# A four-layer adapter chain: the contraction index numbered as (block, chunk, neighbour) instead of (row, chunk)

### Which function is being tuned?

```python
# x: (8, 128, 512); mask: (8, 512, 512) int32; ids: one per batch
x = x + (x @ base_weight.T + base_bias + (x @ A[id0].T) @ B[id0].T)   # layer 0, rank 16
x = x + x @ W1[id1].T                                                 # layer 1, 8 weights
x = x + x @ W2[id2].T                                                 # layer 2, 16 weights
x = x + (x @ W3.T + b3 + coeff * (x @ (2 * mask - 1)))                # layer 3
```

### What was edited?

For the weights of layers 1 and 2 from batch 1 on, chunk c now holds, in partition 32q + j, the feature 128q + 32c + j: the strip on partition group q is unchanged, and the transpose of chunk c reads 32 neighbours in it. Everywhere else a chunk is a run of 128 neighbouring columns, which TensorE's transposes read. From batch 1 on, the activations behind layers 0 and 1 are written in the order (c, q, j), so that `x_turn` gets the numbering of the adapter weights from neighbouring columns too; layers 0 and 3, and batch 0, contract in the natural order. The mask is loaded by chunks of 128 rows. The layers' numbers of instructions, their order and their waits are as before.

```diff
--- before.py
+++ after.py
@@ -71,7 +71,7 @@
         w1_lo = sb("w1_lo", [P, C, D], F32R)
         w2_hi = sb("w2_hi", [P, C, D], F32R)
         w2_lo = sb("w2_lo", [P, C, D], F32R)
-        mask_raw = sb("mask_raw", [P, C * D], I32)
+        mask_raw = sb("mask_raw", [P, C, D], I32)
         sign = sb("sign", [P, C, D], F32R)
 
         a_raw = sb("a_raw", [R, D])
@@ -192,6 +192,16 @@
 
             return ps_wt[1][:].rearrange("p c o -> p (c o)") if isinstance(b, int) and b == 2 else ps_20[:]
 
+        def features(t):
+
+            return t.rearrange("p (q c j) -> p q c j", c=C, j=Q)
+
+        def stored(l, b):
+
+            if l in (1, 2) and not (isinstance(b, int) and b == 0):
+                return x_n[l][:].rearrange("p (c q j) -> p q c j", c=C, j=Q)
+            return features(x_n[l][:])
+
         def as_loaded(raw):
             return raw[:].rearrange("p k j -> p (k j)").rearrange("p (n i) -> p n i", i=D)
 
@@ -239,7 +249,7 @@
 
             def load_mask(b):
                 before(sp, sign_ok, b)
-                sp.dma_start(mask_raw[:], mask[bass.ds(b, 1)].rearrange("a (p c) o -> (a p) (c o)", c=C)).then_inc(mask_ld, 16)
+                sp.dma_start(mask_raw[:], mask[bass.ds(b, 1)].rearrange("a (c p) o -> (a p) c o", c=C)).then_inc(mask_ld, 16)
 
             def store_y(b):
                 sp.wait_ge(y_bias_ok, b + 1)
@@ -402,12 +412,12 @@
             def x1_out(b):
                 act.wait_ge(mm[0], b + 1)
                 before(act, x_ok[2], b)
-                nc.scalar.activation(x_n[1][:], layer0_bank(b), ACT.Copy).then_inc(x_ok[1], 1)
+                nc.scalar.activation(stored(1, b), features(layer0_bank(b)), ACT.Copy).then_inc(x_ok[1], 1)
 
             def signs(b):
                 act.wait_ge(mask_ld, 16 * (b + 1))
                 before(act, mm_sign, b)
-                nc.scalar.activation(sign[:].rearrange("p c o -> p (c o)"), mask_raw[:], ACT.Copy,
+                nc.scalar.activation(sign[:], mask_raw[:], ACT.Copy,
                                      scale=2.0, bias=-1.0).then_inc(sign_ok, 1)
 
             def scale_diff(b):
@@ -518,7 +528,7 @@
                 before(dve, used, 2 * (b - 1))
                 for c in chunks:
                     nc.vector.transpose(dst[:, c, :].rearrange("p (k j) -> p k j", j=Q),
-                                        raw[:].rearrange("p k (j c) -> p c k j", c=C)[:, c]).then_inc(tp, 1)
+                                        raw[:].rearrange("p k (c j) -> p c k j", c=C)[:, c]).then_inc(tp, 1)
 
             def w1_turn(b, chunks=range(C)):
                 w_turn(w1_t, w1_raw, b, w1_ld, w1_lo_ok, w1_tp, chunks)
@@ -560,11 +570,11 @@
             def x2_out(b):
                 before(dve, x_ok[3], b)
                 dve.wait_ge(mm[1], b + 1)
-                nc.vector.tensor_tensor(x_n[2][:], ps_31[:], x_n[1][:], ALU.add).then_inc(x_ok[2], 1)
+                nc.vector.tensor_tensor(stored(2, b), features(ps_31[:]), stored(1, b), ALU.add).then_inc(x_ok[2], 1)
 
             def x3_out(b):
                 dve.wait_ge(mm[2], b + 1)
-                nc.vector.tensor_tensor(x_n[3][:], ps_20[:], x_n[2][:], ALU.add).then_inc(x_ok[3], 1)
+                nc.vector.tensor_tensor(stored(3, b), features(ps_20[:]), stored(2, b), ALU.add).then_inc(x_ok[3], 1)
 
             def y_out(b):
                 dve.wait_ge(diff_ok, b + 1)
@@ -673,7 +683,7 @@
                     before(pe, unit_lo, unit_after(n + k))
                     bank = unit_bank(n + k)
                     for c in range(C):
-                        last = nc.tensor.transpose(bank[:, c, :], raw[:, k, c:D:C], ident[:])
+                        last = nc.tensor.transpose(bank[:, c, :], raw[:, k, c * P:(c + 1) * P], ident[:])
                     last.then_inc(unit_tp, 1)
 
             def x_turn(l, b):
@@ -688,7 +698,7 @@
                 if l == 0 and isinstance(b, int) and b == 1:
                     pe.wait_ge(x_lo_ok[0], 1)
                 for c in range(C):
-                    last = nc.tensor.transpose(ps_xt[1 - l % 2][:, c, :], x_n[rows][:, c:D:C], ident[:])
+                    last = nc.tensor.transpose(ps_xt[1 - l % 2][:, c, :], x_n[rows][:, c * P:(c + 1) * P], ident[:])
                 last.then_inc(x_tp[l], 1)
 
             def a_turn(b):
@@ -696,7 +706,7 @@
                 if isinstance(b, int):
                     pe.wait_ge(a_ld, 16 * (b + 1))
                 for c in range(C):
-                    last = nc.tensor.transpose(ps_at[:, c, :], a_raw[:, c:D:C], ident[0:R, 0:R])
+                    last = nc.tensor.transpose(ps_at[:, c, :], a_raw[:, c * P:(c + 1) * P], ident[0:R, 0:R])
                 last.then_inc(a_tp, 1)
 
             def products(dst, x, hi, lo, chunks=range(C), closes=True):
```

### What did one profiled run look like?

How to read it: one execution, slowest core, us unless ns; L and a number is a source line. 1 busy time by engine, 2 the same in 40 slices (tenths; PEclk the granted TensorE clock), 3 DMA queues, 4 the chain that set the end, 5 groups by cost and what they waited for, 6 DMA issues and landing times.

```text
span 175.8 us, 2641 instructions
## 1 busy us (share of the span) xinstructions
PE 155.5 (88%) x768; PEld 128.0 (73%) x768; DVE 145.0 (82%) x173; ACT 88.7 (50%) x126; POOL 62.2 (35%) x43
## 2 busy tenths in 40 slices
PE   6899999789989899692999999679998929999994
PEld 6687888578867588581788878568786818888773
DVE  0575876989979998989988999999999999946232
ACT  2547345477477458643209571932548332085420
POOL 5400003421886489208302066020872083043020
PEclk9999999999999999998589999978999985899999
DMA  5786499999999497999908993089944930017003
GB/s 164 243 294 194 157 208 320 233 313 261 302 203 244 160 226 229 222 223 392 201 3 201 360 241 63 0 185 355 251 74 108 290 140 0 0 42 260 0 0 119
DMA packets 37102, 32.89 MB, mean 187 GB/s; under 512 B 2214, under 2 KB 31910, under 8 KB 36070
## 3 DMA queue, kind: packets, MB, share of 16 engines
q1 hardware_dynamic: 36880, 32.51, 70.9%
q0 software_dynamic: 144, 0.27, 0.5%
q10 hardware_dynamic: 70, 0.00, 0.0%
HBM read 30.68 MB, written 2.10 MB: 186 GB/s over the span
## 4 chain that ended last, share of the span: by engine, by line
DVE 42%; PE 31%; issue 9%; DMA 8%; SPq 5%; ACT 3%; DVEq 0%; POOL 0%; ACTq 0%; POOLq 0%
DVE w_t L520 20%; PE ps_sign L713 6%; DVE w_lo L533 5%; PE ps L713 5%; DVE x_lo L513 5%; PE ps L705 4%; DVE b_stack L552 4%; PE ps L707 4%; PE ps L706 4%; PE ps_xt L691 3%; DMA w_raw<-in_L_cond_weight_dram 3%; DMA base_raw<-_L_cond_base_weight_dram 3%; DMA b_stack<-bias_lo 2%; DVE x_n L563 2%; DVE w_lo L508 2%
## 5 line engine op out<-in xcount | busy, mean ns | idle before, releaser
L320 POOL TENSOR_TENSOR w_lo<-w_t,w_hi 128x1024 fp32r<-128x1024 f32 x18 | 46.7, 2612 | 42.3 <-ACT w_hi L379 42.3
L520 DVE STREAM_TRANSPOSE w_t<-w_raw 128x512 f32<-128x512 f32 x56 | 57.1, 1077 | 1.2 <-DMA w_raw<-in_L_cond_weight_dram 1.1
L371 ACT ACTIVATE x_hi<-ps_xt 128x512 fp32r<-128x512 f32 x32 | 19.1, 596 | 37.9 <-PE ps_xt L691 37.8
L379 ACT ACTIVATE w_hi<-w_t 128x1024 fp32r<-128x1024 f32 x28 | 28.8, 1054 | 12.3 <-DVE w_t L520 12.3
L513 DVE TENSOR_TENSOR x_lo<-ps_xt,x_hi 128x512 fp32r<-128x512 f32 x32 | 21.8, 680 | 13.8 <-ACT x_hi L371 13.5
L705 PE MATMUL ps<-w_hi,x_hi 128*128 128x512 f32 (+1 forms) x64 | 26.6, 415 | 5.6 <-DVE y_n L573 5.1
L707 PE MATMUL ps<-w_hi,x_lo 128*128 128x512 f32 (+1 forms) x64 | 25.2, 393 | 0.0
L706 PE MATMUL ps<-w_lo,x_hi 128*128 128x512 f32 (+1 forms) x64 | 25.1, 392 | 0.0
L330 POOL TENSOR_TENSOR y_n<-y_n,bias 128x512 f32<-128x512 f32 x7 | 9.0, 1292 | 41.3 <-DVE y_n L573 41.3
L691 PEld LDWEIGHTS ps_xt<-ident,x_n 128*128 128x128 f32 x128 | 20.5, 208 | 3.8 <-DVE x_n L567 1.5
L691 PE MATMUL ps_xt<-ident,x_n 128*128 128x128 f32 x128 | 22.9, 306 | 0.3 <-DVE x_n L563 0.2
(11 more groups left out here) (88 smaller groups left out, 237.4 us busy)
## 6 DMA issues: line engine op xcount, KB each, us to landing
w_raw<-in_L_cond_weight_dram SPq DMA_DIRECT2D x64, 256.0 KB, 4.7
mask_raw<-in_mask_Bx4096x_ik_dram SPq DMA_DIRECT2D x8, 1024.0 KB, 7.1
x_n<-in_x_dram SPq DMA_DIRECT2D x8, 256.0 KB, 5.3
out_dram<-y_n SPq DMA_DIRECT2D x7, 256.0 KB, 4.4
base_raw<-_L_cond_base_weight_dram SPq DMA_DIRECT2D x4, 256.0 KB, 4.6
w_raw<-in_L_cond_W_dram SPq DMA_DIRECT2D x4, 256.0 KB, 5.5
b_raw<-in_L_cond_lora_B_w_dram SPq DMA_DIRECT2D x24, 32.0 KB, 3.3
a_raw<-in_L_cond_lora_A_w_dram SPq DMA_DIRECT2D x8, 32.0 KB, 4.3
```

Source lines behind the costliest of these rows:

```text
L320: nc.gpsimd.tensor_tensor(lo[:, a:e], t_[:, a:e], hi[:, a:e].bitcast(F32), ALU.subtract).then_inc(lo_ok, 1)
L371: nc.scalar.activation(x_hi[spare(l, b)][:], ps_xt[1 - l % 2][:], ACT.Copy).then_inc(x_hi_ok[l], 1)
L379: nc.scalar.activation(dst[:, a:e], src[:, a:e], ACT.Copy).then_inc(ok, 1)
L520: nc.vector.transpose(dst[:, c, :].rearrange("p (k j) -> p k j", j=Q), raw[:].rearrange("p k (j c) -> p c k j", c=C)[:, c]).then_inc(tp, 1)
```

### How long did it take before?

| | before |
|---|---|
| median of three runs | 178.06 us |
| profiled execution: time / span | 177.64 us / 175.8 us |
| TensorE busy (matmul) | 155.5 us (88%) |
| VectorE busy | 145.0 us (82%) |
| ScalarE / GpSimd busy | 88.7 us / 62.2 us |
| granted TensorE clock, mean | 0.951 |
| mask load, 1,024 KB | 7.1 us to landing (median of 8) |
| adapter weights, 256 KB a piece | 4.7 us to landing (median of 64) |

### What was expected?

The prediction took VectorE to bound the kernel, with TensorE next. Shorter weight transposes would take 13 us off the chain, of which 10 us would remain, giving 168 us, with a range of 162 to 179.5 us.

### Did it help?

The kernel now needs 10.7% less time.

The kernel after takes 161.58 us (median of 10 runs, 158.0 to 170.66) against 177.91 us (10 runs of the kernel before); the ratio is 0.8926, with a 95% interval of 0.8872 to 0.898. The ratio is of the fast runs alone, the medians are of all ten: 0.8926 x 177.91 is 158.8 us. The profiled execution took 160.37 us, with a span of 158.5 us (175.8 before) and a mean granted clock of 0.989 (0.951 before).

The account below looks back on a forecast made before the run.

Parts of the forecast that it names:

- VectorE bounds the kernel: VectorE holds 42% of the chain of waits; the adapter weights' block transposes hold 20% of the span, about 35 us.
- The stride makes the transpose slow: VectorE's 56 weight transposes: reading 32 neighbours instead of every fourth float, each falls from 1,077 to about 680 ns.
- The doubt: Against the stride: the small b_t transpose reads runs of 16, scatters its writes, and also takes 1,075 ns.
- TensorE's loads gain some 10 ns each at most: TensorE's weight loads: 208 ns strided against 203 ns for contiguous weights, so little gain from neighbouring columns.
- 13 us come off the chain: Shorter weight transposes free 22 us of VectorE and 35 x 0.37 = 13 us of the chain of waits.
- TensorE takes over as the limit: TensorE, at 31% of the chain, is the next limit and has less to hide behind once VectorE is faster.
- The term for the transposes: VectorE's weight transposes: 13 us off the chain of waits.
- the terms behind it: TensorE has less to hide behind, and the tail and the start stay, so 10 us of the 13 remain.
- The discount of 3 us: Whole kernel: of 13 us off the chain only 10 remain, given TensorE as next limit and unchanged start and tail.
- Mask in rows of 2 KB, adds in runs of 32, as the way to a slower kernel: Transposes stay at 1,077 ns, mask packets lengthen loads, adds grow 100 ns: 182 us; slower by over 2% had chance 0.09.

### Why the prediction had the right cause and too small a gain

The main cause of the outcome (177.91 to 161.58 us) is VectorE's block transposes of the adapter weights: reading 32 neighbours instead of every fourth float, each fell from 1,077 to 678 ns. That edit alone, in the kernel before, gave 160.19 us and a ratio of 0.9051; the whole change without it gave 176.19 us and 0.9946.

- *VectorE bounds the kernel, and the transposes are 20% of the chain.* Right. After the change they are 5% and VectorE 12% of it.
- *The stride makes the transpose slow; about 680 ns after.* Right: 678 ns. The doubt was that b_t, the small transpose of the low-rank weights, took as long with other strides. Its own strided writes were the reason: with neighbouring writes it took 693 ns.
- *TensorE's loads gain some 10 ns each at most, because strided loads took 208 ns and contiguous ones 203.* Wrong in size: they fell to 144 ns. The contiguous loads taken for the comparison were those of the products, ahead of matmuls over 512 columns; these stayed near 190 ns after the change, while a contiguous load ahead of a transpose takes 144 ns. Why the two kinds differ no run tells. It mattered little for the end: with TensorE's transposes strided again, the kernel took 161.08 us and the ratio was 0.9023 instead of 0.8926, with overlapping intervals.
- *13 us come off the chain, and 10 of them remain, because TensorE takes over as the limit and the start and the tail stay.* This is the step that failed: 17.3 us came off the span, and at 161.58 us the time fell 0.4 us below the range of 162 to 179.5. The term for the transposes came out near 12 us; the terms behind it were wrong. The tail did not stay but shortened by 3.2 us, and TensorE, once it was the limit, took back 0.6 us and not 3. The stretches below are told by the start of TensorE's product with the low-rank rows, which comes once a batch.

**The start**, up to batch 4's product, shortened by 2.4 us (83.0 to 80.6). 28 of the 56 transposes ran there, which frees 28 x 0.399 = 11.2 us of VectorE, but most of it was given back: VectorE stood idle for weights that had not landed for 7.6 us in the kernel after, nearly all of it in this stretch, as in these two rows of its timeline (start us, us, line, operation, idle before and what ended it):

```profile
67.85 2.49 DVE L530 STREAM_TRANSPOSE w_t<-w_raw 128x512 f32<-128x512 f32 x4 [4.91 <-DMA w_raw<-in_L_cond_weight_dram]
...
75.85 2.49 DVE L530 STREAM_TRANSPOSE w_t<-w_raw 128x512 f32<-128x512 f32 x4 [1.98 <-DMA w_raw<-in_L_cond_weight_dram]
```

**The three steps** from batch 4's product to batch 7's shortened by 11.7 us (61.7 to 50.0). Their 24 transposes give 24 x 0.399 = 9.6 us. So the transposes gave 2.4 + 9.6 = 12.0 us, close to the 13 us that the prediction took from the chain, but in part by luck: of the chain's 35 us of transposes 19 lay ahead of batch 4, where little came of them, and only 16 in the three steps, where 24 x 1.077 = 25.8 us of them ran. The chain's share was too high a measure for the start and too low a one for the steps.

A second part of the 11.7 us is VectorE's subtractions of the rests, which ran beside those of GpSimd to a different extent. In the second step VectorE's two subtractions of a layer-2 weight took 6.36 us from 103.04 us on in the kernel before and 4.57 us after. In the third they took 4.57 us in both, and it was the low-rank subtraction that was stretched before, to 2.45 us instead of 0.68, beside GpSimd's pair from 141.42 us on. In the first it went the other way: 4.10 us before and 6.32 after. Over the three steps these subtractions (layer-2 and low-rank) took 18.8 us before and 17.5 after, so 1.3 us came from there. (Timelines of VectorE and of GpSimd, kernel before, and one row of VectorE in the kernel after, L543.)

```profile
83.01 4.10 DVE L533 TENSOR_TENSOR w_lo<-w_t,w_hi 128x1024 fp32r<-128x1024 f32 x2
...
92.72 0.69 DVE L513 TENSOR_TENSOR x_lo<-ps_xt,x_hi 128x512 fp32r<-128x512 f32 x1 [0.91 <-ACT x_hi L371]
...
95.87 0.69 DVE L513 TENSOR_TENSOR x_lo<-ps_xt,x_hi 128x512 fp32r<-128x512 f32 x1 [0.25 <-ACT x_hi L371]
...
123.87 4.57 DVE L533 TENSOR_TENSOR w_lo<-w_t,w_hi 128x1024 fp32r<-128x1024 f32 x2
...
141.86 2.45 DVE L552 TENSOR_TENSOR b_stack<-b_t,b_stack 32x512 fp32r<-32x512 f32 x1
```

```profile
102.60 5.72 POOL L320 TENSOR_TENSOR w_lo<-w_t,w_hi 128x1024 fp32r<-128x1024 f32 x2 [7.15 <-ACT w_hi L379]
...
123.86 6.84 POOL L320 TENSOR_TENSOR w_lo<-w_t,w_hi 128x1024 fp32r<-128x1024 f32 x2 [7.20 <-ACT w_hi L379]
...
141.42 5.11 POOL L320 TENSOR_TENSOR w_lo<-w_t,w_hi 128x1024 fp32r<-128x1024 f32 x2 [5.69 <-ACT w_hi L379]
```

```profile
80.58 6.32 DVE L543 TENSOR_TENSOR w_lo<-w_t,w_hi 128x1024 fp32r<-128x1024 f32 x2
```

That GpSimd's work is what stretches them is read from the overlap, and no run took it away.

A third part is TensorE's clock. Before, TensorE stood still for 3.16 us until 83.04 us, waiting for VectorE's subtractions of the low-rank part, and the next 5 us ran at a granted clock of 0.50 (1.2 GHz); the same happened at 144.7 us. The windows of the kernel before, and the one of the kernel after around the same product (stretch, length, busy us of PE, PEld, DVE, ACT and POOL with counts, granted clock, DMA share, GB/s):

```profile
80.00:83.00 3.00, 0.00 (x0) 0.00 (x0) 2.92 (x4) 0.67 (x1) 3.00 (x2) 0.92 0.98 391
83.00:88.00 5.00, 4.96 (x14) 4.02 (x15) 4.95 (x4) 1.19 (x2) 1.89 (x1) 0.50 1.15 202
...
140.00:144.60 4.60, 1.53 (x8) 0.92 (x6) 4.54 (x5) 2.17 (x3) 3.18 (x2) 0.93 0.45 189
144.60:149.80 5.20, 5.12 (x14) 4.18 (x15) 5.14 (x5) 1.20 (x2) 1.93 (x1) 0.50 0.00 0
```

```profile
80.00:85.00 5.00, 4.40 (x21) 3.70 (x22) 4.94 (x4) 1.73 (x3) 5.00 (x2) 1.00 1.10 360
```

After, the wait ahead of that product in the same place is 0.72 us, and the clock there stays at 1.00. (The kernel after has a low stretch of its own earlier, 0.66 from 70 to 75 us, behind the first of the two waits for weights above.) The stretch at 83 us cost VectorE some 1.2 us: from 83.0 to 95.2 us the chain runs over TensorE, and VectorE waited 0.91 and 0.25 us for x from it. That the step was no longer than its neighbours (20.1 us against 20.8) is due to its shorter subtractions, 4.10 us.

Together VectorE lost 9.6 + 1.3 + 1.2 = 12.1 us in the three steps, by its timeline 12.3 (from 83.01 to 144.66 us before, from 80.58 to 129.93 after); 11.7 came off the steps, because TensorE became the limit in the last two.

**The tail**, behind batch 7's product, shortened by 3.2 us (31.1 to 27.9). Nearly all of it lies in the first stretch, up to a group of twelve matmuls that starts at 153.54 us before and at 136.39 us after. There the chain runs over TensorE in both kernels, and the 30 matmuls that the record holds took 8.86 us at a mean clock of 0.65 before and 5.67 us at 1.00 after:

```profile
144.68:153.54 8.86, 8.86 (x30) 7.25 (x31) 8.72 (x7) 1.20 (x2) 1.85 (x1) 0.65 0.00 0
153.54:175.80 22.26, 19.46 (x101) 15.97 (x99) 8.71 (x13) 9.74 (x11) 4.98 (x3) 1.00 0.23 83
```

```profile
130.72:136.39 5.67, 5.67 (x30) 4.75 (x29) 5.64 (x6) 1.72 (x3) 5.67 (x2) 1.00 0.02 7
```

8.86 x 0.65 is 5.8 us, so the clock accounts for this difference. But the clock alone would not have brought it: with the weight transposes strided again, and all else as in the kernel after, TensorE had 1.00 behind batch 7's product and the tail still took 174.7 - 144.5 = 30.2 us, since the chain then ran over VectorE's subtractions and transposes until 154.9 us. It took the full clock and the short transposes together.

- *TensorE takes over as the limit.* Right in kind: the last two steps became 16.2 us with TensorE busy throughout. But VectorE's step fell from 20.83 to 15.84 us, just below, so of the 4.99 us that VectorE lost in such a step 4.6 reached the end (20.8 to 16.2). The discount of 3 us had no row behind it.
- *Mask in rows of 2 KB, adds in runs of 32, as the way to a slower kernel.* Neither cost anything that shows. The mask took 8.0 us to landing (median) instead of 7.1, but it also took 8.0 us in the kernel before with the transposes alone made contiguous, where its rows are 8 KB. Of the two residual adds only the one behind layer 1 writes in runs of 32, 670 ns instead of 674; the one behind layer 2 reads in them, 675 ns instead of 676.

### What carries over to other kernels?

Compare the time per element of one operation with others of the same engine and size: where it is nearly twice theirs, look at the strides of both its source and its destination, since one of them alone was enough here. A block transpose of 512 four-byte elements took 1,077 ns with reads 16 bytes apart and 1,048 with writes 64 bytes apart, and 678 to 693 ns with elements 4 or 8 bytes apart; renumbering a contraction index is a way to mend that without moving data. And when an engine on the chain gets faster, put its whole step against the next engine's step (15.84 us of VectorE against 16.2 us of TensorE here), rather than take a discount off the chain's share.

### What did the runs show of the hardware that was not expected?

- A block transpose with a stride of two floats ran as fast as one without (679 against 678 ns); with four it took 1,077 ns.
- Strided writes slowed a transpose nearly as much as strided reads (1,048 ns with a step of 64 bytes, 693 ns without).
- TensorE's load of 128 columns for a transpose took 208 ns at every fourth column and 144 ns at neighbouring ones.
- A VectorE subtraction of 32 x 512 that takes 0.68 us alone took 2.45 us while GpSimd subtracted beside it; that GpSimd is the cause is read from the overlap.
